# Score and probability tiles turned by VectorE's 32x32 block transposes, with row maxima and sums in two halves

### What is the reference?

```python
q = (query @ Wq + bq).reshape(B, L, NKV, G, HDIM)        # 8 groups of 4 heads, head size 128
k_, v_ = jnp.split(kv @ Wkv + bkv, 2, axis=-1)
scores = jnp.einsum('blkgd,bmkd->bkglm', q, k) * scale
attn = jax.nn.softmax(scores, axis=-1)                    # 64 keys in a row
o = jnp.einsum('bkglm,bmkd->blkgd', attn, v).reshape(B, L, NHEAD * HDIM)
return o @ Wo + bo
```

### Which lines change?

The scores are made as before. VectorE transposes each 32x32 block of them from PSUM into `probs`. A query row of 64 keys is then in two pieces of 32, in neighbouring groups of 32 partitions. Each group gets its part of the maximum and of the sum; ScalarE copies the parts across to the neighbouring group in four small copies, and VectorE joins them. VectorE's transposes also turn the probabilities back, into `scores`. The copies out of PSUM and both turns on TensorE are gone. The mask is laid out to match and is applied in SBUF. In layer 1 VectorE's work on the projected queries and keys is cut into pieces (two, one and two products) around the turn back, and the output projection waits product by product.

```diff
@@ TensorE, step
-                def turn_scores():
-                    pe.wait_ge(a["scores_t_out"], s * 2 + 2)
-                    for hp in range(2):
-                        for b in range(PAIRS):
-                            mm = pe.transpose(scores[:, hp, tok(b)], scores_t[:, b, hp * P:(hp + 1) * P], ident[:])
                         mm.then_inc(a["scores_ready"], 1)
-                def turn_probs():
-                    for hp in range(2):
-                        pe.wait_ge(a["probs_ready"], s * 2 + hp + 1)
-                        for b in range(PAIRS):
-                            mm = pe.transpose(scores[:, hp, tok(b)],
-                                              probs[:, hp, 2 * b:2 * b + 2, :].rearrange("p b k -> p (b k)"), ident[:])
-                        mm.then_inc(a["pt_ready"], 1)
...
-                    pe.wait_ge(a["qk_read"], s * 5 + 5 + GH)
-                    project_out(a, lambda j: bank(h, j), (0, 1))
+                    for i in range(HT):
+                        pe.wait_ge(a["qk_read"], s * 5 + 5 + i + 1)
+                        project_out(a, lambda j: bank(h, j), (i,))
+                elif last:
+                    project_out(a, lambda j: bank(h, j), (2, 3))
                 if not last:
-                    pe.wait_ge(a["qk_read"], s * 5 + 10)
-                if not first:
-                    project_out(a, lambda j: bank(h, j), (2,) if last else (2, 3))
+                    pe.wait_ge(a["qk_read"], s * 5 + (8 if first and layer_of(a) else 10))
...
-                pe.wait_ge(a["pt_split"], s * 2 + 2)
                 for d in range(2):
+                    pe.wait_ge(a["pt_split"], s * 2 + d + 1)
...
-                    if d == 0 and last:
-                        project_out(a, lambda j: bank(h, j), (3,))
@@ ScalarE, step
-                for d in range(2):
-                    act.wait_ge(a["scores_t_ready"], s * 2 + d + 1)
-                    act.activation(scores_t[:, 2 * d:2 * d + 2, :].rearrange("p b n -> p (b n)"), scores[:, d, :], ACT.Copy)\
-                        .then_inc(a["scores_t_out"], 1)
+                def swap_quads(dst, src, ready, done):
+                    act.wait_ge(ready, s * 2 + 2)
+                    for i in range(QUADS):
+                        act.activation(dst[quad(i)].rearrange("p d n -> p (d n)"), src[quad(i ^ 1)].rearrange("p d n -> p (d n)"),
+                                       ACT.Copy).then_inc(done, 1)
+                swap_quads(other_max, row_max_sb, a["part_max"], a["swap_max"])
+                for f in range(2):
+                    act.wait_ge(a["shifted"], s * 2 + f + 1)
+                    act.activation(probs[:, f], probs[:, f], ACT.Exp, scale=SCALE).then_inc(a["exp_done"], 1)
+                swap_quads(other_sum, row_sum_sb, a["part_sum"], a["swap_sum"])
...
-                    if h == 0 and b == 2 and not early_wo:
-                        split_hi(wo_raw, wo_hi, wo_in, n_wo + 1 + layer_of(a), wo_hi_done)
+                if h == 0 and not early_wo:
+                    split_hi(wo_raw, wo_hi, wo_in, n_wo + 1 + layer_of(a), wo_hi_done)
@@ VectorE, step
+                for f in range(2):
+                    dve.wait_ge(a["scores_ready"], s * 2 + f + 1)
+                    dve.transpose(probs[:, f], scores[:, f, :]).then_inc(a["scores_turned"], 1)
...
+                        dve.copy_predicated(probs[:, f].rearrange("p (a h n) -> p a h n", a=2, h=GH),
+                                            masked_out[:, 4 * h + 2 * f:4 * h + 2 * f + 2].unsqueeze(2).broadcast_to([P, 2, GH, S]),
+                                            masked_value[:].unsqueeze(2).unsqueeze(3).broadcast_to([P, 2, GH, S]))\
+                            .then_inc(a["masked"], 1)
...
+                    dve.tensor_reduce(row_max_sb[:, f, :], by_row(probs[:, f]), AX.X, ALU.max).then_inc(a["part_max"], 1)
+                dve.wait_ge(a["swap_max"], s * 4 + 4)
+                dve.tensor_tensor(row_max_sb[:], row_max_sb[:], other_max[:], ALU.max).then_inc(a["row_max"], 1)
...
+                    dve.tensor_reduce(row_sum_sb[:, f, :], by_row(probs[:, f]), AX.X, ALU.add).then_inc(a["part_sum"], 1)
+                dve.wait_ge(a["swap_sum"], s * 4 + 4)
+                dve.tensor_tensor(row_sum_sb[:], row_sum_sb[:], other_sum[:], ALU.add).then_inc(a["row_sum"], 1)
...
+                def turn_probs():
+                    for f in range(2):
+                        dve.wait_ge(a["probs_ready"], s * 2 + f + 1)
+                        dve.transpose(scores[:, f, :], probs[:, f]).then_inc(a["pt_ready"], 1)
...
+                turn_some((0, 1))
+                if last:
+                    add_out(a, s, 0, (0,), norm=4 * layer_of(a) + 2)
+                turn_probs()
+                turn_some((2,))
+                if last:
+                    add_out(a, s, 0, (1,), norm=4 * layer_of(a) + 2)
+                probs_t_low()
+                turn_some((3, 4))
                 if not first:
                     values_low()
```

More of the change, by code:

```diff
@@ L33 @@
 PAIRS = HB // 2
+QUADS, BLK = 4, 32
+ROWS = 2 * GH * S // BLK
 EXPERTS, RANK = 8, 16
@@ L80, in bass_two_layers @@
         v_lo = sb("v_lo", [P, PAIRS, DH], F32R)
-        probs = sb("probs", [P, 2, HB, S])
+        probs = sb("probs", [P, 2, 2 * GH * S])
         bo_row = sb("bo_row", [P, D])
@@ L87, in bass_two_layers @@
         o_lo = sb("o_lo", [P, GH, HALF], F32R)
-        row_max_sb = sb("row_max_sb", [P, 2, HB])
-        row_sum_sb = sb("row_sum_sb", [P, 2, HB])
-        row_inv_sb = sb("row_inv_sb", [P, 2, HB])
+        row_max_sb = sb("row_max_sb", [P, 2, ROWS])
+        row_sum_sb = sb("row_sum_sb", [P, 2, ROWS])
+        row_inv_sb = sb("row_inv_sb", [P, 2, ROWS])
+        other_max = sb("other_max", [P, 2, ROWS])
+        other_sum = sb("other_sum", [P, 2, ROWS])
         cos = sb("cos", [P, NT])
@@ L94, in bass_two_layers @@
         rot = sb("rot", [P, 4, HALF])
-        masked_out = sb("masked_out", [P, B, S], U8)
+        masked_out = sb("masked_out", [P, B // 2, S], U8)
         masked_value = sb("masked_value", [P, 1])
@@ L161, in bass_two_layers @@
         att = [{n: sem(f"{n}{layer}") for n in (
-            "scores_t_ready",
-            "scores_t_out",
             "scores_ready",
+            "scores_turned",
             "masked",
+            "part_max",
+            "swap_max",
             "row_max",
@@ L168, in bass_two_layers @@
             "exp_done",
+            "part_sum",
+            "swap_sum",
             "row_sum",
@@ L205, in half, with qk_order @@
             return slice(h * HALF, (h + 1) * HALF)
+        def qk_order(first, layer):
+            if not first:
+                return tuple(range(GH + 1))
+            return (GH,) + tuple(range(GH)) if layer else tuple(range(GH))
         def qk_done(a):
             return a["qk_out"] if layer_of(a) else a["qk_read"]
-        probs_flat = probs[:].rearrange("p a b k -> p (a b k)")
+        probs_flat = probs[:].rearrange("p a n -> p (a n)")
         bias_rows = (bo_row[:], probs_flat[:, 0:D])
         gate_wide_sb = probs_flat[:, D:].rearrange("p (t n) -> p t n", n=P)
-        scores_t = probs_flat.rearrange("p (b n) -> p b n", b=PAIRS)
         q_by_seq = q[:].rearrange("p a n -> p (a n)").rearrange("p (b h s) -> p b h s", b=HB, h=GH)
@@ L221, in by_seq, with quad, by_row, over_keys @@
             return ap.rearrange("p (b s) -> p b s", s=S)
-        def turned_heads(ap, hp):
-            return ap[:, :, hp * P:(hp + 1) * P]
+        def quad(i):
+            return slice(i * BLK, (i + 1) * BLK)
+        def by_row(ap):
+            return ap.rearrange("p (n r) -> p n r", r=BLK)
+        def over_keys(rows):
+            return rows.unsqueeze(2).broadcast_to([P, ROWS, BLK])
         def o_view(o, d, odd):
@@ L255, in bass_two_layers @@
         red = rot[:, 3, 128:128 + 2 * TILES * STREAMS].rearrange("p (a t n) -> p a t n", a=2, n=STREAMS)
-        pool_terms = [rot[:, 0:2, :], probs[:].rearrange("p a b k -> p a (b k)")]
+        pool_terms = [rot[:, 0:2, :], probs[:]]
         mix_bank = [ring[:, b, :] for b in (5, 0)]
@@ L335, in _ @@
             sp.dma_start(bias_rows[0], bo0.partition_broadcast(P)).then_inc(row_in, 16)
-            for i in range(2):
-                sp.dma_start(probs[S * i:S * i + S].bitcast(I32).rearrange("p a b k -> p (a b) k"),
-                             mask.rearrange("b q k -> q b k")).then_inc(mask_in, 16)
+            for i in range(QUADS):
+                for a in range(2):
+                    sp.dma_start(probs[quad(i), 0, :].bitcast(I32).rearrange("p (b a r) -> p a b r", a=2, r=BLK)[:, a],
+                                 mask.rearrange("(b odd) (a c) (kh r) -> odd kh a c b r", odd=2, a=2, kh=2)[i // 2, i % 2, a])\
+                        .then_inc(mask_in, 16)
             load_wo(0, 0)
@@ L408, in norm_turn, with project_qk @@
                     last.then_inc(zt_ready, 1)
```

(183 more changed lines are left out.)

26 lines of the change are left out of this document (2 added, 24 removed).

### What did one profiled run look like?

The page is one execution under the profiler, slowest core; times in us unless marked ns, Lnnn a source line. Parts: engine busy times, 40 slices in busy tenths (PEclk is TensorE's granted clock), DMA queues, the critical chain, the costliest instruction groups (busy, mean ns, idle before and its releaser), DMA issues.

```text
span 1280.0 us, 17536 instructions
## 1 busy us (share of the span) xinstructions
PE 1180.1 (92%) x6248; PEld 944.5 (74%) x6248; DVE 747.5 (58%) x1822; ACT 428.9 (34%) x758; POOL 405.3 (32%) x255
## 2 busy tenths in 40 slices
PE   6999999999999999999999999999999999995404
PEld 5788888888888888787778888888888888875101
DVE  6433333333333333576876666666666666687998
ACT  5633333333333332423232213232323221247204
POOL 4622222222213030432372525252525253410002
PEclk9999999999999999999999999999999999998757
DMA  9120202020202020100220202020101100000001
GB/s 287 35 83 1 82 0 82 0 82 0 82 0 75 7 74 1 47 21 1 82 74 9 74 9 74 8 74 8 63 19 33 49 4 31 2 1 1 0 0 66
DMA packets 45236, 52.56 MB, mean 41 GB/s; under 512 B 7568, under 2 KB 24592, under 8 KB 45200
## 3 DMA queue, kind: packets, MB, share of 16 engines
q1 hardware_dynamic: 44240, 51.02, 12.2%
q0 software_dynamic: 384, 1.05, 0.5%
q10 hardware_dynamic: 576, 0.02, 0.0%
HBM read 49.99 MB, written 2.10 MB: 41 GB/s over the span
## 4 chain that ended last, share of the span: by engine, by line
PE 83%; DVE 12%; ACT 2%; issue 1%; DMA 1%; SPq 0%; DVEq 0%; POOL 0%; ACTq 0%
PE ring L388 23%; PE ring L390 22%; PE ring L389 22%; PE scores L474 4%; PE ring L569 4%; DVE rot L1473 2%; DVE rot L1469 2%; PE scores L484 2%; PE scores L498 2%; DVE rot L1471 2%; PE ring L506 1%; DMA wq_raw<-in_wq 1%; PE scores L407 1%; DVE z_lo L1179 1%; DVE ring L1514 0%
## 5 line engine op out<-in xcount | busy, mean ns | idle before, releaser
L388 PE MATMUL ring<-z_hi,wq_hi 128*128 128x512 f32 x512 | 202.5, 396 | 2.5 <-DVE z_lo L1179 2.5
L388 PE MATMUL ring<-wo_hi,o_hi 128*128 128x512 f32 x512 | 203.4, 397 | 0.1
L390 PE MATMUL ring<-wo_hi,o_lo 128*128 128x512 f32 x512 | 199.8, 390 | 0.0
L390 PE MATMUL ring<-z_hi,wq_lo 128*128 128x512 f32 x512 | 199.6, 390 | 0.0
L389 PE MATMUL ring<-z_lo,wq_hi 128*128 128x512 f32 x512 | 199.5, 390 | 0.0
L389 PE MATMUL ring<-wo_lo,o_hi 128*128 128x512 f32 x512 | 199.5, 390 | 0.0
L1200 DVE TENSOR_TENSOR x<-ring,x 128x512 f32<-128x512 f32 x128 | 88.3, 690 | 186.9 <-PE ring L390 186.8
L1056 POOL TENSOR_TENSOR probs<-probs,row_inv_sb 128x512 f32<-128x512 f32 x64 | 65.5, 1044 | 326.9 <-DVE row_inv_sb L1230 326.9
L852 ACT ACTIVATE o_hi<-ring 128x512 fp32r<-128x512 f32 x128 | 68.0, 601 | 250.2 <-PE ring L569 250.2
L1247 DVE TENSOR_TENSOR probs_t_lo<-scores,probs_t_hi 128x512 fp32r<-128x512 f32 x64 | 41.2, 687 | 166.8 <-ACT probs_t_hi L826 166.4
L388 PEld LDWEIGHTS ring<-z_hi,wq_hi 128*128 128x128 f32 x512 | 96.2, 188 | 21.9 <-DVE z_lo L1179 2.7
(11 more groups left out here) (260 smaller groups left out, 2120.8 us busy)
## 6 DMA issues: line engine op xcount, KB each, us to landing
wq_raw<-in_wq SPq DMA_DIRECT2D x16, 1024.0 KB, 7.1
wo_raw<-in_wo SPq DMA_DIRECT2D x16, 1024.0 KB, 5.4
wk_raw<-in_wkv SPq DMA_DIRECT2D x8, 256.0 KB, 6.4
wv_raw<-in_wkv SPq DMA_DIRECT2D x8, 256.0 KB, 2.7
wk_raw<-in_wk SPq DMA_DIRECT2D x8, 256.0 KB, 7.3
wv_raw<-in_wv SPq DMA_DIRECT2D x8, 256.0 KB, 2.8
out_x<-x SPq DMA_DIRECT2D x8, 256.0 KB, 2.2
rot<-in_ctx_t SPq DMA_DIRECT2D x4, 256.0 KB, 5.9
```

Source lines behind the costliest of these rows:

```text
L388: pe.matmul(dst, hi_a[c], hi_b[c], start=(c == 0), stop=False)
L390: last = pe.matmul(dst, lo_a[c], hi_b[c], start=False, stop=stop and c == n - 1)
```

### What were the times without the change?

| | |
|---|---|
| median of 3 runs | 1283.73 us (1283.58 to 1283.99) |
| the profiled execution's own time | 1281.85 us |
| its span | 1280.0 us |
| granted TensorE clock over the span | 0.969 |
| TensorE busy | 1180.1 us (92%) |
| VectorE busy | 747.5 us (58%) |
| ScalarE busy | 428.9 us (34%) |
| GpSimd busy | 405.3 us (32%) |
| TensorE share of the chain that ended last | 83% |

### What was predicted before the run?

The prediction took TensorE to bound the kernel: 28 us gained in layer 0 plus 14 us in layer 1, less 4 us for the last steps, make 38 us, so 1246 us, with a range of 1230 to 1266.

### Did it help?

Faster: a run takes 3.6% less time than it did.

| | before | after |
|---|---|---|
| median | 1283.86 us (4 runs) | 1237.64 us (4 runs, 1236.46 to 1238.06) |
| span of the profiled execution | 1280.0 us | 1234.7 us |
| TensorE busy | 1180.1 us | 1127.8 us |
| VectorE busy | 747.5 us | 856.5 us |
| ScalarE busy | 428.9 us | 458.4 us |

The ratio is 0.9639 (95% interval 0.9622 to 0.9655): 46.2 us less. The changed kernel's profile is of the execution that took 1236.46 us. VectorE is busy for 109 us more in a kernel that is 46 us shorter.

A forecast was written before the change was run, and what follows sets the result against it.

The forecast's parts named there:

- TensorE bounds both layers, and a step loses 1.74 us of its work: Both layers: TensorE is busy for all of a 33.23 us step; its two turns, 0.87 us each, go, leaving 31.49 us.
- Layer 0 gains the full 1.74 us for 16 steps, 28 us: Layer 0: VectorE's 22 us idle a step fits the new work, so the full 1.74 us counts for 16 steps: 28 us.
- Four block transposes at 0.69 us, two swaps of about 1.1 us: Softmax on VectorE: four transposes a step at 0.69 us each, like other 512-column instructions, and two swaps, about 1.1 us.
- The strongest way to a slower end: Transposes of 4-byte elements or the mask copy take two to three times a plain instruction; layer 1's wait grows 4 us: 1290 us.
- The fifth product of queries and keys is read 23.3 us after the scores end: Layer 1, VectorE: 10 us of softmax, five products of 2.1 us each, turn back and low parts end near 23.3 us.
- In layer 1 TensorE wants that fifth product at about 22.5 us: Layer 1: TensorE wants the fifth product read at about 22.5 us, waits 0.8 us, and a step saves only 0.9: 14 us.
- VectorE's longer chain ends too late in layer 1: Layer 1: VectorE's chain ends near 23.3 us, after TensorE wants the fifth product at about 22.5 us: a 0.8 us wait.
- The last steps of the two attentions cost 4 us: Last step of each attention: no projection is left to hide the longer softmax, so 4 us are added.

### Why the time lay inside the forecast range although layer 1 was misread

The forecast was 1246 us, 38 us less than before; 1237.6 us were measured, 46.2 us less. The main cause of the measured 46.2 us is that TensorE, busy for the whole of every steady step, lost 16 transposes a step, and that VectorE's longer softmax stayed hidden behind TensorE's projections. A steady step fell from 33.23 to 31.45 us. With 16 unread transposes a step put back on TensorE, and all else as changed, a step took 33.35 us and the kernel 1292.2 us, against 1237.6 us as changed and 1283.9 us before.

That the time fell into the range of 1230 to 1266 us says little for the mechanism. The range held both outcomes: with the full 28 us in layer 1 as well, the same sum gives 52 us and 1232 us. The steps of the prediction one by one:

- **TensorE bounds both layers, and a step loses 1.74 us of its work.** Right. It was 1.78 us.
- **Layer 0 gains the full 1.74 us for 16 steps, 28 us.** Right: from its first to its last score product, 15 steps, the layer got 27.3 us shorter.
- **Four block transposes at 0.69 us, two swaps of about 1.1 us.** Right. Taken singly, a transpose of 128x512 took 0.70 us from PSUM and 0.72 us back (medians of 64). The 1.1 us for a swap were put down without a row; VectorE sat idle for 1.05 us at each swap, whose four copies ScalarE made in 0.98 us. The Trainium skill, "Vector Engine (DVE) Microarchitecture Reference", section 3.8, says that the transposing front end keeps up one element per cycle and lane. The traces agree: a transpose took about as long as VectorE's plain 512-column instructions (0.69 us).
- **The strongest way to a slower end was that the transposes or the mask copy take two to three times as long as a plain instruction: 1290 us.** It did not come: the transposes took the times above, and a mask copy 0.78 us against 0.74 before. The price was also too low for its own premise. A wait of 0.8 + 4 us against 1.74 us gained is 3.1 us lost a step; 16 steps of that and the 4 us for the ends, less the 28 us of layer 0, make about 1309 us.
- **The fifth product of queries and keys is read 23.3 us after the scores end.** Right: in the step looked at the scores end at 881.0 us and the fifth product is read at 904.25.
- **In layer 1 TensorE wants that fifth product at about 22.5 us, two output tiles ahead of the value product, and waits 0.8 us a step, so layer 1 saves only 14 us.** Wrong, and this is the step that failed. In the changed program all four output tiles wait product by product, and the full wait stands behind the last of them. The fifth product is wanted only at 908.87 us, 4.6 us after it is read. TensorE did not wait for it in any step, and 13 steady steps of layer 1 gained 23.2 us. With tiles 2 and 3 made to wait for all five products, as the prediction had it, TensorE waited for that reading by up to 1.4 us in 14 steps, the kernel took 1250.0 us, and a step of layer 1 took 32.1 to 32.55 us. So the forecast's 0.9 us of saving a step was what its reading of the waits gives (32.3 us a step on average, against 33.23 before); the arithmetic was sound and the waits were misread.
- **VectorE's longer chain ends too late in layer 1.** It does not. With every VectorE transpose done twice, which made VectorE busy for about 2 us more in a step of layer 1, steady steps stayed at 31.45 us and the kernel took 1243.2 us; the fourth product was then read 2.0 us ahead of the output tile that needs it, instead of 3.9.
- **The last steps of the two attentions cost 4 us.** Too much, and in the wrong place. The last step and what follows it came out 1.7 us longer in layer 0 and 0.2 us shorter in layer 1. Another 2.2 us were lost ahead of the first scores, mostly to the clock of the profiled execution: by the granted clocks in the rows below, an estimated 1.7 us. The costliest end was one that the prediction did not name: steps 1 and 2 of layer 1, 1.5 us longer instead of 3.6 us shorter.

These rows are from the start of the changed kernel, and then from the run whose output tiles wait as in the kernel before, which is the same program up to there (the granted clock is the third number from the right):

```profile
22.00:24.00 2.00, 2.00 (x8) 1.50 (x7) 2.00 (x7) 0.00 (x0) 1.81 (x2) 0.63 0.47 168
24.00:26.00 2.00, 2.00 (x6) 1.58 (x5) 1.66 (x6) 1.23 (x3) 2.00 (x3) 0.52 1.04 396
```

```profile
22.00:24.00 2.00, 2.00 (x11) 1.63 (x10) 1.80 (x7) 0.13 (x2) 1.48 (x2) 1.00 0.44 115
24.00:26.00 2.00, 2.00 (x11) 1.65 (x9) 1.86 (x3) 2.00 (x4) 2.00 (x2) 1.00 1.03 393
```

The first scores began at 36.20 us at the low clock and at 33.93 us without it; in the kernel before they began at 34.03 us, at 1.00. The low clock there stands in three of the five traces of changed kernels, with means of 0.50 to 0.70 in these stretches, which lie mostly at 1.2 GHz. Whether the change makes it likelier is not shown.

What TensorE did at the start of layer 1 can be read from its rows (in brackets: idle before, and what ended it):

```profile
619.88 0.58 PE L568 MATMUL ring<-probs_t_hi,v_hi 64*128 64x256 f32 x2 [3.89 <-DVE probs_t_lo L1250]
...
625.87 2.95 PE L491 MATMUL scores<-q,k 128*64 128x256 f32 x16 [3.06 <-POOL q L1035]
```

and from two stretches around the second of them (the granted clock is the third number from the right):

```profile
621.00:625.80 4.80, 1.81 (x18) 1.52 (x15) 4.70 (x8) 3.97 (x5) 2.53 (x3) 0.77 0.02 5
625.90:628.90 3.00, 3.00 (x17) 1.48 (x17) 1.83 (x4) 0.00 (x0) 3.00 (x1) 0.63 0.00 0
```

The first step has no output projection of an earlier step to hide the softmax behind. TensorE waits 3.9 us for VectorE's low parts, then 3.1 us for the queries, and then makes the scores in 2.95 us instead of 1.95, at a granted clock of 0.63. The changed program also projects the keys ahead of the queries in this step, where the one before took them last. No run took these waits away or put that order back, so their share is read from the trace and not tested.

### What carries over to other kernels?

Where one engine is busy for the whole of a step, moving work from it to a less busy engine pays in full as long as the longer chain ends before the busy engine needs it. That room is set by which wait stands ahead of which piece of work: count the waits product by product in the changed program, not from the one before. Here the same work on VectorE was worth 46 us of gain, 34 us of gain or 36 us of loss, by where four waits stood.

### What did the runs show of the hardware that was not expected?

A wait of TensorE cost more than its length. With the old waits of the output tiles back, steady steps of layer 1 had waits of 3.7 to 4.2 us and were 5.5 to 6.8 us longer than 31.45. The stretch that lay wholly in the idle time (907 to 909 us) still shows a granted clock of 1.00; the 0.50 came behind it, while TensorE was busy again (912 to 914 us). In the next step, whose wait was 4.2 us long, it had set in before the wait ended. After waits of 0.8 us the clock stayed at 1.00 in the step looked at. In the changed kernel itself it happened at the start of layer 1, as shown above, and at the end of layer 0, where TensorE waited 1.84 us for the low parts of the output (the granted clock is the third number from the right):

```profile
518.00:520.00 2.00, 0.15 (x3) 0.07 (x1) 2.00 (x4) 1.98 (x5) 1.26 (x2) 1.00 0.79 241
520.00:522.00 2.00, 2.00 (x7) 1.57 (x8) 1.69 (x8) 0.98 (x2) 0.00 (x0) 0.71 1.07 383
522.00:524.00 2.00, 2.00 (x6) 1.55 (x5) 1.96 (x4) 0.00 (x0) 1.26 (x1) 0.50 0.56 151
524.00:526.00 2.00, 2.00 (x10) 1.64 (x9) 2.00 (x3) 0.00 (x0) 2.00 (x3) 0.93 0.00 0
```

The granted clock was 0.50, that is 1.2 GHz, in the stretch from 522 to 524 us, in which TensorE was busy throughout, and from 521.05 to 524.03 us matmuls followed each other at 0.43 us instead of 0.23. The Trainium skill, "TensorE: Matmul & The Clock Gate", Part 1, says that the throttled state is the default and that activity releases it; these stretches agree, with the fall behind idle time and the return under steady work.

The length of a wait alone did not decide whether the clock fell. At the start of the kernel TensorE waits for VectorE's low parts in every run, at the same place; first the kernel before, then the changed one:

```profile
20.95 0.50 PE L388 MATMUL ring<-z_hi,wq_hi 128*128 128x512 f32 x1 [2.50 <-DVE z_lo L1179]
```

```profile
21.54 0.50 PE L407 MATMUL ring<-z_hi,wq_hi 128*128 128x512 f32 x1 [1.89 <-DVE z_lo L1171]
```

After the 2.50 us the clock stayed at 1.00, after the 1.89 us it was 0.63 and then 0.52. In the four other traces it fell after waits of 1.89 and 1.90 us and stayed at 1.00 after 2.12 and 2.27 us.
